# Criss-cross attention on eight cores: another order of work for the last four row groups, four line slots, later loads

**Profile.** How to read it: one execution, slowest core, us unless ns; L and a number is a source line. 1 busy time by engine, 2 the same in 40 slices (tenths; PEclk the granted TensorE clock), 3 DMA queues, 4 the chain that set the end, 5 groups by cost and what they waited for, 6 DMA issues and landing times.

```text
span 518.4 us, 10320 instructions; the slowest of 8 cores (513.1 to 518.4 us)
## 1 busy us (share of the span) xinstructions
PE 496.1 (96%) x3010; PEld 368.2 (71%) x3010; DVE 323.2 (62%) x661; ACT 190.5 (37%) x549; POOL 168.7 (33%) x140
## 2 busy tenths in 40 slices
PE   3999999999999999857999999999999999999997
PEld 2766666666666666526888888888888888888885
DVE  0655555555556666645666677667766677677773
ACT  0533333333333333533344244424442444244410
POOL 1000000000000000261664566466646664666470
PEclk9999999999999999987999999999999999999999
DMA  7999999999999999947274457435643574457222
GB/s 207 325 346 320 315 328 332 328 326 327 329 325 321 325 333 258 317 161 202 88 241 145 161 186 243 141 156 192 245 139 157 193 242 140 157 194 243 83 82 81
DMA packets 26699, 119.68 MB, mean 231 GB/s; under 512 B 3198, under 2 KB 3198, under 8 KB 16542
## 3 DMA queue, kind: packets, MB, share of 16 engines
q1 hardware_dynamic: 26646, 119.03, 69.6%
HBM read 85.39 MB, written 33.55 MB: 229 GB/s over the span
## 4 chain that ended last, share of the span: by engine, by line
PE 92%; DMA 4%; SPq 1%; DVE 1%; issue 1%; ACT 0%; DVEq 0%; ACTq 0%
PE ps_y L757 12%; PE ps_y L869 11%; PE ps_y L871 11%; PE ps_y L870 11%; PE ps_z L817 10%; PE ps_y L764 6%; PE ps_t L825 6%; PE ps_t L859 6%; PE ps_e L787 3%; PE ps_e L783 3%; PE ps_p L803 3%; PE ps_z L844 3%; PE ps_z L843 3%; PE ps_z L842 3%; DMA row_sums<-ost 2%; DMA tiles<-x_rows 1%
## 5 line engine op out<-in xcount | busy, mean ns | idle before, releaser
L389 POOL TENSOR_TENSOR x_lo<-tiles,x_hi 128x512 fp32r<-128x512 f32 x64 | 82.7, 1294 | 117.4 <-ACT x_hi L474 117.4
L869 PE MATMUL ps_y<-wv_hi,t_hi 128*128 128x512 f32 x256 | 105.9, 414 | 0.5 <-DVE t_lo L634 0.5
L871 PE MATMUL ps_y<-wv_hi,t_lo 128*128 128x512 f32 x256 | 100.5, 393 | 0.0
L870 PE MATMUL ps_y<-wv_lo,t_hi 128*128 128x512 f32 x256 | 99.8, 390 | 0.0
L481 ACT ACTIVATE t_hi<-ps_t 128x512 fp32r<-128x512 f32 x64 | 38.1, 595 | 154.9 <-PE ps_t L859 154.7
L395 POOL TENSOR_TENSOR xb<-tiles,gbv 128x512 f32<-128x512 f32 x64 | 82.6, 1292 | 1.2 <-DVE ost L664 1.2
L664 DVE SCALAR_TENSOR_TENSOR ost<-ps_y,scale,xb 128x512 f32<-128x512 f32 x64 | 47.9, 749 | 47.7 <-PE ps_y L871 46.0
L629 DVE COPY x_turned<-ps_t 128x512 f32<-128x512 f32 x32 | 22.1, 691 | 88.5 <-PE ps_t L825 88.5
L401 POOL TENSOR_TENSOR wv_lo<-xb,wv_hi 128x512 fp32r<-128x512 f32 x4 | 5.1, 1300 | 214.9 <-ACT wv_hi L491 214.9
L757 PEld LDWEIGHTS ps_y<-tiles,wqk 128*128 128x128 f32 x256 | 47.0, 194 | 37.7 <-issue 32.5
L757 PE MATMUL ps_y<-tiles,wqk 128*128 128x256 f32 x256 | 65.2, 398 | 8.6 <-DMA tiles<-x_rows 8.6
(11 more groups left out here) (59 smaller groups left out, 676.8 us busy)
## 6 DMA issues: line engine op xcount, KB each, us to landing
tiles<-x_rows SPq DMA_DIRECT2D x31, 1024.0 KB, 15.3
x_lines_in<-x_lines SPq DMA_DIRECT2D x32, 512.0 KB, 14.7
row_sums<-ost SPq DMA_DIRECT2D x64, 256.0 KB, 12.7
tiles<-x_cols SPq DMA_DIRECT2D x16, 1024.0 KB, 8.5
tiles<-row_sums SPq DMA_DIRECT2D x15, 1024.0 KB, 6.5
out<-ost SPq DMA_DIRECT2D x15, 1024.0 KB, 4.8
tiles<-x_rows SPq DMA_DIRECT2D x4, 256.0 KB, 7.3
xb<-w_v SPq DMA_DIRECT2D x1, 1024.0 KB, 16.1
```

The source lines that it names most:

```text
L389: nc.gpsimd.tensor_tensor(x_lo[:, r, :], x_col(c, r), f32(x_hi[:, r, :]), ALU.subtract).then_inc(xcl_ok, 1)
L869: nc.tensor.matmul(bank, t_hi[:, r, l], wv_hi[:, ck, :], start=ck == 0, stop=False)
L870: nc.tensor.matmul(bank, t_hi[:, r, l], wv_lo[:, ck, :], start=False, stop=False)
L871: last = nc.tensor.matmul(bank, t_lo[:, r, l], wv_hi[:, ck, :], start=False, stop=ck == CK - 1)
```

**Timings so far.**

| measured | value |
|---|---|
| three timed runs | 524.76, 525.09, 594.61 us; median 525.09 us |
| the profiled execution | 519.89 us, slowest core's span 518.4 us |
| spans of the eight cores | 513.1 to 518.4 us, mean granted clock of TensorE 0.988 to 0.993 |
| TensorE busy | 496.1 us (96%) |
| VectorE, ScalarE, GpSimd busy | 323.2, 190.5, 168.7 us |
| DMA over the span | 119.68 MB, mean 231 GB/s |

**Computes.**

```python
q = einsum('oc,bchw->bohw', Wq, x) + bq      # 64 channels
k = einsum('oc,bchw->bohw', Wk, x) + bk      # 64 channels
v = einsum('oc,bchw->bohw', Wv, x) + bv      # 512 channels
energy_H = einsum('bchw,bciw->bhwi', q, k)   # own column, own pixel masked out
energy_W = einsum('bchw,bchj->bhwj', q, k)   # own row
attn = softmax(concatenate([energy_H, energy_W], -1), -1)
out = einsum('bciw,bhwi->bchw', v, attn_H) + einsum('bchj,bhwj->bchw', v, attn_W)
return gamma[0] * out + x
```

**Patch.** It unrolls the last four row groups on TensorE, VectorE and ScalarE and puts them in another order. The energies of the last two groups and of the first column group stand ahead of the last three groups' row sums; the exponentials, the transposition of the statistics and the first column group's maximum move up with them. Copies of row totals go from VectorE to ScalarE and have a PSUM bank of their own. SyncE gets four slots instead of three for the transposed lines and so loads each group's lines one group earlier. Gamma and the bias of v are loaded after the store of group 29 and not before the last seven groups; the second column tile one group later; the third after the last store. The small transfers of group 30's sums (`late_sums`) come ahead of the large read of the earlier ones, and the stores of groups 30 and 31 behind all of them.

```diff
-L_RING = 3
+L_RING = 4
...
-WV_SPLIT = NR - 4
+MORE_COLS_AT = NR - 4
...
             load_lines(row(2))
             load_x(row(5))
+            load_lines(row(3))
             load_x(row(6))
-            for g in range(NR):
+            for g in range(NR - LATE):
                 if row(g + AHEAD):
                     load_x(row(g + AHEAD))
                 if g == WV_AT:
                     sp.dma_start(xb[:, :, :].rearrange("p r n -> p (r n)"), w_v).then_inc(wv_in, 16)
-                    sp.dma_start(gam[:, :], gamma.to_broadcast([P, 1])).then_inc(b_in, 16)
-                    sp.dma_start(gbv[:, :], b_v.to_broadcast([P, C])).then_inc(b_in, 16)
-                if COLS_AT <= g < COLS_AT + C_RING:
-                    load_cols(group(NR + g - COLS_AT))
+                if g == COLS_AT:
+                    load_cols(c0)
+                if g == MORE_COLS_AT:
+                    load_cols(group(NR + 1))
                 if row(g + L_RING):
                     load_lines(row(g + L_RING))
-                if g == NR - LATE:
-                    load_early_sums(c0)
-                if g >= NR - LATE:
-                    late_sums(row(g))
                 store_sums(row(g))
-
+            sp.dma_start(gam[:, :], gamma.to_broadcast([P, 1])).then_inc(b_in, 16)
+            sp.dma_start(gbv[:, :], b_v.to_broadcast([P, C])).then_inc(b_in, 16)
+            late_sums(row(NR - 2))
+            load_early_sums(c0)
+            late_sums(row(NR - 1))
+            store_sums(row(NR - 2))
+            store_sums(row(NR - 1))
+            load_cols(group(NR + 2))
...
# ScalarE
+            keep_lower(row(NR - 2))
+            exps(row(NR - 3))
+            pt_high(row(NR - 3))
+            exps(row(NR - 2))
+            wv_high(0)
+            wv_high(1)
+            keep_lower(row(NR - 1))
+            turn_even(row(NR - 1))
+            pt_high(row(NR - 2))
+            wv_high(2)
+            exps(row(NR - 1))
+            wv_high(3)
+            pt_high(row(NR - 1))
+            xc_high(c0, 0)
+            xc_high(c0, 1)
+            keep_row_sums()
+            exps(c0)
+            row_factor(c0)
+            xc_high(c0, 2)
+            pt_high(c0)
+            xc_high(c0, 3)
...
# VectorE
+            top_energy(row(NR - 3))
+            keep_upper(row(NR - 2))
+            keep_sums(row(NR - 4), 0)
+            keep_sums(row(NR - 4), 1)
+            top_energy(row(NR - 2))
+            keep_own(row(NR - 2))
+            keep_upper(row(NR - 1))
+            turn_odd(row(NR - 1))
+            top_energy(row(NR - 1))
+            keep_own(row(NR - 1))
+            keep_sums(row(NR - 3), 0)
+            keep_sums(row(NR - 3), 1)
+            top_energy(c0)
+            keep_row_tops()
+
+            dve.wait_ge(stat_top_ok, 2)
+            joint_top(c0)
+            row_below(c0)
+            keep_sums(row(NR - 2), 0)
+            keep_sums(row(NR - 2), 1)
+            keep_sums(row(NR - 1), 0)
+            keep_sums(row(NR - 1), 1)
+            pt_low(c0)
+            scale_bias()
...
# TensorE
+            row_sums(row(NR - 4))
+            energies(row(NR - 2))
+            project_own(row(NR - 1))
+            transpose_exps(row(NR - 3))
+            project_other(row(NR - 1))
+            turn_x(row(NR - 1))
+            transpose_exps(row(NR - 2))
+            energies(row(NR - 1))
+            row_sums(row(NR - 3))
+            energies(c0)
+            transpose_exps(row(NR - 1))
+            transpose_stats()
+            row_sums(row(NR - 2))
+            row_sums(row(NR - 1))
+            transpose_exps(c0)
+            energies(group(NR + 1))
             column_sums(c0, 0)
             column_sums(c0, 1)
```

More of the change, by code:

```diff
@@ L210, in criss_cross @@
         stat_mm = sem("stat_mm")
-        stat_ok = sem("stat_ok")
+        stat_top_ok = sem("stat_top_ok")
+        stat_sum_ok = sem("stat_sum_ok")
         small = sem("small")
@@ L312, in late_sums @@
             def late_sums(g):
+                tile_done(last_in_slot(sums_slot(c0)))
                 for pair in range(PAIRS):
@@ L491, in wv_high, with keep_row_sums, turn_even @@
                 nc.scalar.activation(wv_hi[:, ck, :], xb[:, ck, :], ACT.Copy).then_inc(wv_hi_ok, 1)
-            for g in range(-3, NR):
-                keep, weigh, turn = row(g + 2), group(g + 1), row(g + 3)
+            def keep_row_sums():
+                act.wait_ge(stat_mm, 1)
+                for half in range(2):
+                    rows = slice(half * (H // 2), (half + 1) * (H // 2))
+                    nc.scalar.activation(row_sum_t[rows, :], ps_t[1][0:H // 2, half * WH:(half + 1) * WH],
+                                         ACT.Copy).then_inc(stat_sum_ok, 1)
+            def turn_even(g):
+                for r in range(LOADED, LINES):
+                    if g.turned(r) % 2 == 0:
+                        keep_turned(g, r)
+            c0 = group(NR)
+            for g in range(-3, NR - 4):
+                keep, weigh, turn = row(g + 2), row(g + 1), row(g + 3)
                 if keep:
@@ L498, in _ @@
                     exps(weigh)
-                if g == NR - 1:
-                    row_factor(weigh)
-                if weigh:
                     pt_high(weigh)
[L503 to L512, removed]
+                turn_even(turn)
+            keep_lower(row(NR - 2))
[19 more added lines that the diff above has]
+            xc_high(c0, 3)
             zt_high(c0, 0)
@@ L666, in output, with keep_row_tops, turn_odd @@
                                                op0=ALU.mult, op1=ALU.add).then_inc(y_ok, 1)
[L668 to L678, removed]
+            def keep_row_tops():
+                dve.wait_ge(stat_mm, 1)
+                for half in range(2):
+                    rows = slice(half * (H // 2), (half + 1) * (H // 2))
+                    nc.vector.tensor_copy(row_top_t[rows, :],
+                                          ps_t[0][0:H // 2, half * WH:(half + 1) * WH]).then_inc(stat_top_ok, 1)
+            def turn_odd(g):
+                for r in range(LOADED, LINES):
+                    if g.turned(r) % 2 == 1:
+                        keep_turned(g, r)
+            c0 = group(NR)
+            for g in range(-3, NR - 4):
+                now, keep, weigh, turn = row(g), row(g + 2), row(g + 1), row(g + 3)
                 if weigh:
                     top_energy(weigh)
[L681 to L685, removed]
                 if keep:
@@ L692, in _ @@
                     keep_own(keep)
[L693 to L700, removed]
+                turn_odd(turn)
+            top_energy(row(NR - 3))
[21 more added lines that the diff above has]
+            scale_bias()
+            dve.wait_ge(stat_sum_ok, 2)
             row_total(c0)
@@ L849, in transpose_stats @@
                 pe.wait_ge(turned_ok[0], (NR * TURNED + 1) // 2)
+                pe.wait_ge(turned_ok[1], NR * TURNED // 2)
                 nc.tensor.transpose(ps_t[0][0:H // 2, 0:P], row_top[:, :], ident[:, :])
-                nc.tensor.transpose(ps_t[0][0:H // 2, P:2 * P], row_sum[:, :], ident[:, :]).then_inc(stat_mm, 1)
+                nc.tensor.transpose(ps_t[1][0:H // 2, 0:P], row_sum[:, :], ident[:, :]).then_inc(stat_mm, 1)
             def transpose_joined(c, r):
@@ L872, in project_v, with turn_x @@
                 last.then_inc(y_mm, 1)
-            for g in range(-3, NR):
-                now, project, energy, weigh = row(g), row(g + 3), group(g + 2), group(g + 1)
+            def turn_x(g):
+                for r in range(LOADED, LINES):
+                    transpose_x(g, r)
+            c0 = group(NR)
+            for g in range(-3, NR - 4):
+                now, project, energy, weigh = row(g), row(g + 3), row(g + 2), row(g + 1)
                 if now:
                     row_sums(now)
-                if project:
-                    project_own(project)
+                project_own(project)
                 if weigh:
                     transpose_exps(weigh)
[L882 to L885, removed]
+                project_other(project)
+                turn_x(project)
                 if energy:
                     energies(energy)
-                if g == NR - 2:
-                    transpose_stats()
-            c0 = group(NR)
+            row_sums(row(NR - 4))
[14 more added lines that the diff above has]
+            energies(group(NR + 1))
             column_sums(c0, 0)
             column_sums(c0, 1)
-            pe.wait_ge(stat_ok, 4)
+            pe.wait_ge(stat_top_ok, 2)
+            pe.wait_ge(stat_sum_ok, 2)
             transpose_joined(c0, 0)
```

**Outcome.** The edit hardly moved the run time (-0.47%).

The change takes 522.8 us (median of five; four of them 522.2 to 522.9 us) against 525.1 us before (median of five; four of them 524.8 to 525.1 us): ratio 0.9953, 95% interval 0.9938 to 0.9968. It is 2.3 us faster, where about 6 us were forecast, and ends 0.3 us above the range given. The profiled execution took 522.18 us; its cores' spans are 517.6 to 520.6 us.

The account below looks back on a forecast made before the run. The prediction took a chain of transfers at the seam between the stages as the bound: the first join about 6 us earlier, passed on whole by the column stage, 525.1 less 6 giving 519 us, between 515 and 522.5 us.

Parts of the forecast that it names:

- a transfer chain bounds the seam between the stages: Between row and column stages, about 216 to 243 us: waits chain from group 29's store (10.44 us) to the join at 240.54 us.
- this store lands in 4 to 5 us in an emptier queue: Seam: group 29's store of sums, 10.44 us before, should land in 4 to 5 us, near 227 us.
- the gain can be read from core 0: Seam: the profile's first join at 240.54 us and 3.34 us lost to group 30's lines were the basis for about 6 us.
- The forecast of 234 to 235 us for the join: End of the seam: the column stage's first join should start at 234 to 235 us, against 240.5 us.
- only the seam can change: Whole kernel: TensorE is never idle away from the seam, so only about 216 to 243 us can change.
- TensorE and VectorE get through the last row sums earlier: Seam, group 31's row sums: TensorE reaches them at about 225 not 228.4 us, VectorE has copied them by 227.5 not 233.5 us.
- the small transfers land in 2.7 to 3.5 us: Seam, after SyncE's last issue near 231.5 us: landing takes 2.7 us more, perhaps 3.5 us behind the early read.
- the bias and the third column tile have slack: Open end of the seam: these loads, moved later, have slack; no size given.
- the column stage passes a gain at the first join on whole: Column stage behind the seam: bound by TensorE, it passes on the whole gain of about 6 us.

**Why the prediction was right in its direction and wrong in its size.**

**The main cause.** The change has two halves that pull against each other. Its transfer side (four line slots, bias and column tiles later, small transfers ahead of the large read, last stores behind) frees the kernel from slow transfers: alone it took 517.6 us against 521.0 us (ratio 0.9932). Its new order of the computation costs more than that gives where transfers are quick: it makes the first join of the column stage 3 us later, 27.4 us after the last projection of q and k instead of 24.0 us with the transfer side alone, and single cores' spans rise from 515.2 to 519.75 us. With both, the kernel took 521.4 to 522.9 us in every setting measured, while the old one depends on how fast transfers are. With 3% more bytes in the row stage (64 KB more read per row group) the old kernel went from 521.5 to 528.2 us and more, and the changed one stayed at 521.4 to 522.2 us. Timed where the old kernel took 525.1 us, the change gained 2.3 us; where it took 519.8 to 521.5 us, the change took 522.5 us. The forecast was read from a trace with quick transfers, and with those the change is no gain at all; that its direction came out right is owed, as far as the runs show, to the slower transfers of the timing, so to luck.

**That a transfer chain bounds the seam between the stages: right for most cores.** The chain to the first join ran through the store of group 29 on six cores of the recorded trace and on five of a second one, where it took 7.14 us to land on core 2. On the slowest core of that second trace it ran through ScalarE's split of Wv, its exponentials and VectorE instead. With the transfer side alone the join waited for computation on every core, and came 23.9 to 24.4 us after the last projection instead of 23.8 to 27.3 us. That this store lands in 4 to 5 us in an emptier queue came true: 3.8 to 4.7 us with only the bias and two column tiles later.

**That the gain can be read from core 0: wrong.** The page shows the slowest core. There the first join came 29.3 us after the last projection, on the seven others 23.4 to 25.5 us. Core 0 had lost 3.34 us to late lines, which the others had not. The forecast of 234 to 235 us for the join was about where the other seven stood already (234.7 to 237.4 us), so 6 us were never there in that execution. The timed executions took 5 us more, and no trace shows where their joins stood; the forecast took a gain read from the one kind off the time of the other (525.1 less 6). The recorded execution had quick transfers: 325 to 327 GB/s per core between 50 and 195 us, like a second trace of the old kernel at 520.1 us (323 to 326 GB/s).

**That only the seam can change: right for a quick queue, wrong for a slow one.** Each group's lines are loaded into the slot that three groups earlier left; on core 0 those of group 29, asked for at 197.93 us, were used at 216.3 us, so they had some 18 us, and those of group 30, asked for at 204.57 us, were wanted 15 us later and used at 223.06 us. Lines took 14.7 us to land on that core (median), up to 21.1 us. With more bytes in the queue one load took 18.86 us, and TensorE lost 8.5 us to lines in five waits, partly ahead of the last projection, which started at 215.9 to 221.7 us instead of 211 to 213 us. A fourth slot gives one group more (6.6 us). On a quick queue it is worth nothing: alone, ratio 1.0003.

**That TensorE and VectorE get through the last row sums earlier: wrong, and the step that cost most.** The sums of group 31 were to start at 225 us and be copied by 227.5 us. On core 7 they started at 229.1 us and were copied at 233.0 us. The new order does take away what it was made for, the old kernel's wait of 3.7 us for the exponentials of the first column group (core 0). But TensorE's waits between 211 and 247 us rose from a mean of 7.2 us to 11.2 us, as the small transfers, and with them the join, hang on the last copies. Three waits made the row sums late: 1.0 us for ScalarE, which kept group 31's k only after two pieces of the split of Wv; 2.0 us for VectorE's copies of q and k, stretched from 0.26 to 1.3 us each by GpSimd's half of that split; 2.4 us for the copy of group 30's sums, which now stood behind the first column maxima on VectorE. Moving three of ScalarE's four pieces of the split behind group 31's exponentials, where the fourth stood already, and nothing else, took away the first two and left the third at 2.5 us: the first join came 24.5 us after the projection (mean) instead of 27.4 us, and single cores' spans fell from 519.75 to 516.4 us. Even so the transfer side alone is faster (515.2 us), so no version of the new order tried here earns anything. What these two take where transfers are slow wasn't tried.

The Trainium skill explains the stretched copies: "SBUF — State Buffer", section "Who interferes with whom", says that a VectorE copy in a mode that uses both of its ports shares one pair with GpSimd, and that whichever is second waits for the whole instruction of the other. The trace agrees: the copies that met GpSimd took 1317 and 1222 ns, its instructions 1.27 and 1.32 us, and each copy ended about 0.1 us behind the instruction it met.

**That the small transfers land in 2.7 to 3.5 us: too short.** The last took 5.45 us on core 7, 4.7 to 6.2 us on the others. They were issued right behind the early read and ahead of four stores, and the DMA engines were 96% busy from 235 to 240 us. With the transfer side alone the same order of transfers did no harm, since everything came some 3 us earlier and landed before the column sums were done. TensorE's clock also came back later: it was granted 0.51 from 240 to 245 us, after 5 us in which it was busy for 1.61 us; the old kernel's core 0 had 0.50 from 235 to 240 us and 0.97 from 240 to 245 us.

**That the bias and the third column tile have slack: right.** No wait for either stands in the column stage; from 245 us on neither kernel's slowest core shows a wait of TensorE.

**That the column stage passes a gain at the first join on whole: right.** With the transfer side alone the join came 1.6 us sooner after the projection than in the old kernel (means 24.0 and 25.7 us) and the spans were 1.7 us shorter; with the later split of Wv it came 2.9 us sooner than in the change, and the spans were 3.4 us shorter.

**What stays open.** That transfers were slower where the change was timed, and that this is why the old kernel took 525.1 us there, is inferred. There the change's row stage moved 317 to 319 GB/s, against 322 to 325 GB/s for the same kernel beside the experiments, and its lines took 16.6 to 18.4 us to land against 13.4 to 15.8 us (each core's median). No trace of the old kernel at 525 us was taken, and the one recorded for it, at 519.89 us, moved as much as those beside the experiments, so whether the chip or the moment makes the difference isn't known. The additional reads are also 28 more issues of SyncE; bytes and issues were not varied apart. How the protection divides between the fourth slot and the later loads was not tried with slow transfers; with quick ones the later loads alone gave 0.9968.

**What to carry to other kernels.**

The page is of the slowest core: look at the same wait on all cores before pricing it, and measure distances from a fixed event of the core, not from the start. A reordering moves other engines' work too: before pulling VectorE's SBUF-to-SBUF copies or a short ScalarE step forward, see what GpSimd runs beside them and what stands ahead of them in the queue. To learn how far a kernel hangs on transfers, add a few per cent of bytes and see whether its time moves.

**What the runs showed that was not expected.**

- The same kernel took 525.1 us in one set of timings and 520.3 to 521.5 us (medians) in three others, a difference about twice the effect studied; the changed kernel took 522.2 to 522.9 us and 522.5 us.
- Filling a row stage whose DMA engines are already 99% to 100% busy with 3% more bytes cost 7 us in a kernel with three line slots and nothing measurable in one with four slots and later loads.
- A copy of 64x128 values, 0.26 us by itself, took 1.3 us beside a GpSimd instruction of 1.27 us. VectorE's copies of sums from PSUM were not stretched in that way: in the version with the later split, two took 1.27 us beside GpSimd and 1.29 us in the change without it.
